# Half squared norms in the bias of the Gram copy, attention products copied by ScalarE, normalisation ahead of the low part of value tile 0

## What was changed

- The half norms are no longer spread and added by TensorE. ScalarE's copy of the distance Gram becomes two activations of 128 x 256 with minus the half norms of their rows as a bias; `symmetrise` transposes that copy onto the bank. The diagonal squares are taken from the PSUM bank instead of from the copy, `spread` of kind 1 and the four L552 transposes leave, and the copy waits for the half norms (`half_ready`).
- ScalarE copies the two attention products to SBUF (`copy_agg`) instead of the spread reciprocal sums, and VectorE multiplies these copies by the spread sums in PSUM.
- On VectorE `norm_shift` and `normalise` stand ahead of the low part of value tile 0, and `gauss_start` stands earlier. On TensorE the distance matrix's `symmetrise` goes behind `values_head` of tile 0 (middle slots) or behind `transpose_x` (seam slots). On ScalarE, in seam slots, the Gram copy goes behind `normalise`, and `split_xt` ahead of the high part of value tile 1.

```diff
@@ -510,7 +510,7 @@
             def symmetrise(s, j, l, kind):
-                pe.wait_ge(gram_copied[s], j * 4 + (2 * l + kind + 1))
+                pe.wait_ge(gram_copied[s], j * 6 + (3 * l + 2 * kind + 1))
                 bank, half = halves(psum[s][:, (3, 1)[kind], :]), halves(M[s][:, (1, 3)[kind], :])
                 for n in range(NT):
                     for m in range(NT):
...
             def norm_rows(s, j, l, values_in_bank=True):
-                pe.wait_ge(mat_ready[s], j * 4 + (2 * l + 1))
+                pe.wait_ge(mat_ready[s], j * 2 + (l + 1))
                 if values_in_bank:
                     pe.wait_ge(vl_ready[s], j * 4 + (2 * l + 1))
                 for t in range(NT):
                     last = flip(psum[s][:, 0, t * P:(t + 1) * P], squares(M[s][:, 2, :])[:, t, :])
                 last.then_inc(bc_done[s], 1)
-                pe.wait_ge(mat_ready[s], j * 4 + (2 * l + 2))
-                for n in range(NT):
-                    for t in range(NT):
-                        last = mm(halves(psum[s][:, 1, :])[:, n, t * P:(t + 1) * P],
-                                  squares(M[s][:, 2, :])[:, NT + t, :], ident[:], is_transpose=True,
-                                  start=False, stop=(n == NT - 1 and t == NT - 1), skip_group_check=True)
-                last.then_inc(dist_done[s], 1)
...
@@ -633,8 +626,8 @@
                 gram(s, js, l, 1)
                 symmetrise(s, js, l, 0)
                 layer2(r, jr)
+                values_head(s, l, 0)
                 symmetrise(s, js, l, 1)
-                values_head(s, l, 0)
                 values_tail(s, l, 0)
                 values_head(s, l, 1)
                 transpose_x(r, jr, 1)
@@ -673,12 +666,12 @@
                     sum_rows(r, jn)
                 symmetrise(s, js, l, 0)
                 values_head(s, l, 0)
-                symmetrise(s, js, l, 1)
                 values_tail(s, l, 0)
                 values_head(s, l, 1)
                 values_tail(s, l, 1)
                 if jn is not None:
                     transpose_x(r, jn, 0)
+                symmetrise(s, js, l, 1)
...
-            def sum_row(s, j):
-                act.wait_ge(rb_done[s], j + 1)
-                run(M[s][:, 0, :], psum[s][:, 1, :]).then_inc(rrow_ready[s], 1)
+            def copy_agg(s, j):
+                for o, bank in enumerate((3, 0)):
+                    if o == 0:
+                        act.wait_ge(att_sum[s], j * 3 + 3)
+                    else:
+                        act.wait_ge(s_done[s], j + 1)
+                    act.wait_ge(agg_done[s], j * 2 + (o + 1))
+                    run(M[s][:, 1 + o, :], psum[s][:, bank, :]).then_inc(agg_copied[s], 1)
...
             def copy_gram(s, j, l, kind):
                 act.wait_ge(gram_done[s], j * 4 + (2 * l + kind + 1))
-                run(M[s][:, (1, 3)[kind], :], psum[s][:, (3, 1)[kind], :]).then_inc(gram_copied[s], 1)
+                if kind == 0:
+                    run(M[s][:, 1, :], psum[s][:, 3, :]).then_inc(gram_copied[s], 1)
+                    return
+                act.wait_ge(half_ready[s], j * 2 + (l + 1))
+                for n in range(NT):
+                    run(halves(M[s][:, 3, :])[:, n, :], halves(psum[s][:, 1, :])[:, n, :], ACT.Identity,
+                        bias=rnq[s][:, 1, n:n + 1]).then_inc(gram_copied[s], 1)
...
             def gauss(s, j, l):
-                act.wait_ge(dist_done[s], j * 2 + (l + 1))
+                act.wait_ge(sym_done[s], j * 4 + (2 * l + 2))
                 for n in range(NT):
                     run(halves(M[s][:, 1, :])[:, n, :], halves(psum[s][:, 1, :])[:, n, :], ACT.Exp,
                         scale=inv_s2[l][:], bias=gbias[s][:, n:n + 1]).then_inc(gauss_ready[s], 1)
...
@@ -958,16 +962,16 @@
                 if jn is not None:
                     shift_x(r, jn)
                 if jn is not None:
-                    sum_row(r, jn)
-                copy_gram(s, js, l, 1)
+                    copy_agg(r, jn)
                 if jn is None:
                     last_normalise(r, jr)
                 split_v(s, js, l, 0)
                 if jn is not None:
                     normalise(r, jn, 0)
+                copy_gram(s, js, l, 1)
+                if jn is not None:
+                    split_xt(r, jn, 0)
                 split_v(s, js, l, 1)
-                if jn is not None:
-                    split_xt(r, jn, 0)
...
             def scale_agg(s, j):
-                dve.wait_ge(rrow_ready[s], j + 1)
-                for o, bank in enumerate((3, 0)):
-                    dve.wait_ge(agg_done[s], j * 2 + (o + 1))
-                    tt(M[s][:, 1 + o, :], psum[s][:, bank, :], M[s][:, 0, :],
+                dve.wait_ge(rb_done[s], j + 1)
+                for o in range(NT):
+                    dve.wait_ge(agg_copied[s], j * 2 + (o + 1))
+                    tt(M[s][:, 1 + o, :], psum[s][:, 1, :], M[s][:, 1 + o, :],
                        ALU.mult).then_inc(scaled_ready[s], 1)
...
-            def spread(s, kind):
-                nc.vector.tensor_copy(
-                    squares(M[s][:, 2, :])[:, NT * kind:NT * (kind + 1), :],
-                    rnq[s][:, kind, :].unsqueeze(2).to_broadcast([P, NT, P])).then_inc(mat_ready[s], 1)
-
             def squares_l(s, j, l):
-                dve.wait_ge(gram_copied[s], j * 4 + (2 * l + 1))
+                dve.wait_ge(gram_copied[s], j * 6 + (3 * l + 1))
...
             def spread_l(s, j, l):
                 dve.wait_ge(rn_ready[s], j * 2 + (l + 1))
-                spread(s, 0)
+                nc.vector.tensor_copy(
+                    squares(M[s][:, 2, :])[:, 0:NT, :],
+                    rnq[s][:, 0, :].unsqueeze(2).to_broadcast([P, NT, P])).then_inc(mat_ready[s], 1)
...
             def gauss_start(s, j, l):
-                dve.wait_ge(gram_copied[s], j * 4 + (2 * l + 2))
+                dve.wait_ge(gram_done[s], j * 4 + (2 * l + 2))
                 for n in range(NT):
                     ins = nc.vector.tensor_tensor_reduce(
-                        squares(M[s][:, 2, :])[:, 2 + n, :], M[s][:, 3, n * (nodes + P):n * (nodes + P) + P], ident[:],
+                        squares(M[s][:, 2, :])[:, 2 + n, :], psum[s][:, 1, n * (nodes + P):n * (nodes + P) + P], ident[:],
                         2.0, 0.0, ALU.mult, ALU.add, diag[s][:, 1, n:n + 1])
                 own(s, j, ins)
                 ts(gbias[s][:], diag[s][:, 1, :], -0.5, inv_s2[l][:], ALU.mult, ALU.mult)
-                own(s, j, ts(rnq[s][:, 1, :], diag[s][:, 1, :], -0.5, None, ALU.mult))
-                spread(s, 1)
+                ts(rnq[s][:, 1, :], diag[s][:, 1, :], -0.5, None, ALU.mult).then_inc(half_ready[s], 1)
...
                 split_x2(r, jr)
+                gauss_start(s, js, l)
                 spread_l(s, js, l)
-                gauss_start(s, js, l)
                 norm_stats(r, jr, 2)
                 norm_var(r, jr, 2)
-                split_v(s, js, l, 0)
                 norm_shift(r, jr, 2)
                 normalise(r, jr, 2)
+                split_v(s, js, l, 0)
                 cosine_start(s, js, l)
                 split_xt(r, jr, 1)
@@ -1461,8 +1461,8 @@
                 split_z(s, j, 1, 1, 1)
                 last_norm_shift(r, j)
                 squares_l(s, j, 1)
+                gauss_start(s, j, 1)
                 spread_l(s, j, 1)
-                gauss_start(s, j, 1)
                 cosine_start(s, j, 1)
                 kernel_rows(s, j, 1)
```

More of the change, by code:

```diff
@@ L171, in gnn_stack @@
         rb_done = sems("rb_done")
-        rrow_ready = sems("rrow_ready")
+        agg_copied = sems("agg_copied")
         scaled_ready = sems("scaled_ready")
@@ L200, in gnn_stack @@
         bc_done = sems("bc_done")
-        dist_done = sems("dist_done")
+        half_ready = sems("half_ready")
         masked_ready = sems("masked_ready")
@@ L911, in start @@
                 prepare(6)
-                sum_row(0, 0)
+                copy_agg(0, 0)
                 mirror(6)
@@ L967, in seam_slot @@
                     normalise(r, jn, 0)
-                split_v(s, js, l, 1)
+                copy_gram(s, js, l, 1)
                 if jn is not None:
                     split_xt(r, jn, 0)
+                split_v(s, js, l, 1)
             def last_slot(s, j, r):
```

## The computation

```python
z_l = einsum('bnd,ed->bne', h, W_lang)
z_g = einsum('bnd,ed->bne', h, W_grav)
v = einsum('bnd,ed->bne', h, W_V)
zn = z_l / maximum(norm(z_l, axis=-1, keepdims=True), EPS)
A_l = maximum(einsum('bnd,bmd->bnm', zn, zn), 0.0) * not_eye
sq = sum(z_g * z_g, axis=-1, keepdims=True)
d2 = maximum(sq + swapaxes(sq, -1, -2) - 2.0 * einsum('bnd,bmd->bnm', z_g, z_g), 0.0)
A_g = exp(-d2 / (2.0 * sigma * sigma)) * not_eye
K = w_l * rows_normalised(A_l * mask) + (1.0 - w_l) * rows_normalised(A_g * mask)
out = einsum('bnd,ed->bne', einsum('bnm,bmd->bnd', K, v), W_O)
x = layernorm(x + out)
```

## Where the time went without the edit

| | |
|---|---|
| median of the runs | 2030.36 us (2030.22 to 2030.42, 3 runs) |
| the profiled execution | 2030.99 us, of which its span 2029.2 us |
| TensorE | busy 2000.1 us (99%), 13308 matmuls and transposes |
| VectorE | busy 1664.5 us (82%) |
| ScalarE | busy 1054.2 us (52%) |
| GpSimd | busy 149.4 us (7%) |
| moved by DMA | 44.67 MB, mean 22 GB/s |

### One profiled run, no edit

The page is one execution under the profiler, slowest core; times in us unless marked ns, Lnnn a source line. Parts: engine busy times, 40 slices in busy tenths (PEclk is TensorE's granted clock), DMA queues, the critical chain, the costliest instruction groups (busy, mean ns, idle before and its releaser), DMA issues.

```text
span 2029.2 us, 34335 instructions
## 1 busy us (share of the span) xinstructions
PE 2000.1 (99%) x13308; PEld 1809.8 (89%) x13308; DVE 1664.5 (82%) x4431; ACT 1054.2 (52%) x1964; POOL 149.4 (7%) x199
## 2 busy tenths in 40 slices
PE   7999999999999999999999999999999999999998
PEld 6889999989989989999989988988999998998987
DVE  5677878888788888878888787888878888887886
ACT  5545546455554645546455554645545454554643
POOL 0000010100001000010100001000010100001010
PEclk9999999999999999999999999999999999999999
DMA  4100010000001000010000001000000000001000
GB/s 146 52 11 12 1 42 1 12 32 12 32 1 42 1 11 32 1 42 1 31 13 11 32 1 42 1 11 32 12 32 1 32 11 11 32 1 43 1 11 32
DMA packets 23667, 44.67 MB, mean 22 GB/s; under 512 B 2640, under 2 KB 2896, under 8 KB 23504
## 3 DMA queue, kind: packets, MB, share of 16 engines
q1 hardware_dynamic: 23504, 42.48, 6.2%
HBM read 25.70 MB, written 16.78 MB: 21 GB/s over the span
## 4 chain that ended last, share of the span: by engine, by line
PE 94%; DVE 4%; ACT 1%; issue 1%; DMA 0%; SPq 0%; POOLq 0%; POOL 0%; DVEq 0%; ACTq 0%
PE psum L505 12%; PE psum L490 12%; PE psum L341 11%; PE psum L349 8%; PE psum L479 8%; PE psum L480 8%; PE psum L431 6%; PE psum L538 5%; PE psum L345 5%; PE psum L532 4%; PE psum L531 4%; PE psum L435 3%; PE psum L517 3%; PE psum L587 1%; PE psum L594 1%; PE psum L588 1%
## 5 line engine op out<-in xcount | busy, mean ns | idle before, releaser
L1024 DVE TENSOR_TENSOR zs<-psum,zs 128x512 fp32r<-128x512 f32 (+1 forms) x456 | 265.6, 609 | 84.8 <-ACT zs L724 81.4
L724 ACT ACTIVATE zs<-psum 128x512 fp32r<-128x512 f32 (+1 forms) x456 | 233.3, 535 | 163.5 <-PE psum L490 107.0
L505 PE MATMUL psum<-xs,zs 128*128 128x256 f32 x2048 | 268.3, 284 | 0.0
L505 PEld LDWEIGHTS psum<-xs,zs 128*128 128x128 f32 x2048 | 256.1, 191 | 2.4
L724 ACT ACTIVATE vs<-psum 128x512 fp32r<-128x512 f32 x128 | 75.9, 593 | 270.1 <-PE psum L538 268.0
L349 PE MATMUL psum<-ident,full 128*128 128x128 f32 x1348 | 188.5, 276 | 10.2 <-DMA full<-in_L_gnn_wk_dram 5.0
L349 PEld LDWEIGHTS psum<-ident,full 128*128 128x128 f32 x1348 | 150.7, 141 | 47.4 <-DVE full L1118 31.7
L724 ACT ACTIVATE full<-psum 128x512 f32<-128x512 f32 x160 | 91.7, 593 | 157.6 <-PE psum L349 109.4
L431 PE MATMUL psum<-vs,zs 128*128 128x512 f32 x512 | 141.5, 398 | 1.6 <-ACT vs L724 1.6
L341 PE MATMUL psum<-vs,zs 128*128 128x512 f32 x512 | 139.0, 393 | 1.1 <-DVE vs L1024 1.1
L1100 DVE BATCH_NORM_STATS2 stats<-full 128x6 f32<-128x512 f32 x192 | 129.8, 690 | 4.4
(11 more groups left out here) (210 smaller groups left out, 5135.4 us busy)
## 6 DMA issues: line engine op xcount, KB each, us to landing
full<-in_x_dram SPq DMA_DIRECT2D x32, 512.0 KB, 4.1
out_dram<-full SPq DMA_DIRECT2D x31, 512.0 KB, 3.0
full<-in_L_gnn_W_lang_dram SPq DMA_DIRECT2D x2, 1024.0 KB, 5.3
full<-in_L_gnn_W_grav_dram SPq DMA_DIRECT2D x2, 1024.0 KB, 6.8
full<-in_L_gnn_W_O_dram SPq DMA_DIRECT2D x2, 1024.0 KB, 5.6
full<-in_L_gnn_W_V_dram SPq DMA_DIRECT2D x2, 1024.0 KB, 5.1
out_dram<-full SPq DMA_DIRECT2D x2, 256.0 KB, 2.0
full<-in_adj_dram SPq DMA_DIRECT2D x1, 256.0 KB, 2.6
```

What stands on the lines that cost most here:

```text
L505: last = mm(halves(bank)[:, n, :], y[:, e, n * P:(n + 1) * P], HTH[s][:, e, :], start=(y is ZH[s][kind] and e == 0 and n == 0), stop=(y is ...
L724: return nc.scalar.activation(dst, src, func, **kw)
L1024: return tt(dst, src, plain(hi), ALU.subtract)
```

## Forecast, written ahead of the run

TensorE was taken to bound the middle slots, a chain through VectorE and ScalarE the seams. Savings of 12.0, 9.0, 0, 6.1 and 1.2 less 0.3 sum to 28.0 us, from 2030.36 to 2002.4; range 1994 to 2014.

## Measured

Faster: a run takes 1.3% less time than it did.

The changed kernel takes 2003.64 us (median of 4 runs, 2002.56 to 2004.09), and the kernel before, run beside it, 2030.29 us. The ratio is 0.9868, with a 95% interval of 0.9855 to 0.9881: 26.7 us faster. The forecast was 2002.4, its range 1994 to 2014. The profiled execution took 2002.56 us, of which the span is 2000.7.

What follows compares the result with a forecast made beforehand.

Steps and rivals of the forecast that it cites:

- Middle slot, 0.75: Before another middle slot: waits of 0.28 and 0.12 us at the transposes of x and 0.36 of L552 transposes go.
- Middle slot into a seam, 0.60: Middle slot leading into a seam: 0.15 us charged for the adjacency product waiting on ScalarE's queue, 0.60 saved.
- Scaling 0.63 sooner: In a seam, scaling starts when the row sums stand in PSUM, 0.63 us sooner, without waiting for ScalarE's row copy.
- the two copies of the products cost nothing: Seam: two 0.59 us copies lie within ScalarE's 3.53 us wait; without that cover they would cost 1.1.
- Biased copy, 0.47 each and 0.83 for the pair: ScalarE's two biased Gram copies: 0.83 us for the pair (0.36 + 0.47), with bounds 0.65 and 1.02.
- Seam into a middle slot, 0.38: Seam's end: the next projection starts at 972.30 instead of 972.68, 0.38 us saved, 6.1 over 16 seams.
- Seam into a seam, 0: ScalarE's queue from normalisation to adjacency product: 0.54 + 0.19 - 0.72 = 0.01 us, so nothing saved in 15 seams.
- VectorE's reads from PSUM, nothing added: Diagonal squares read from PSUM add nothing; by the skill's access costs, 31 x 0.13 = 4 us against the change.
- The ends: Into the last slot 0.75 plus 0.43 for its own transposes, 1.2 us; the start's extra ScalarE copy, -0.3.
- The first: Rival: middle-slot waits stay and seams give nothing; 12 us won, 2018; chance 0.09 for 2014 to 2026.
- The second: Rival: nothing is late in the seam, each of 31 gains 0.95; 54 us, 1976; chance 0.06 for below 1994.
- The third: Rival: slower, ScalarE's queue at the seam's end bounds; each microsecond beyond the pair's 0.83 costs 31 us; chance 0.04.

Runs made afterwards that it cites:

- tile 3 first: Changed kernel with the adjacency product's tiles in the order 3, 1, 2, 0 instead of 1, 2, 0, 3: 1997.09 us.
- the row copy put back: Changed kernel with ScalarE again copying the spread reciprocal rows, and VectorE multiplying the attention products in PSUM by that copy: 2021.93 us.

## Looking back

### Why the prediction was right, step by step

- **Middle slot, 0.75: measured 0.81.** The mechanism holds: both waits went, and nothing took their place. Its two terms were each off. The transposes are worth 0.44, not 0.36 (four put back cost 0.44; with the new order on both sides it is 26.37 against 25.93): the prediction counted from L552's first start, but the two transposes ahead of them also take less when no more follow, 0.13 instead of 0.21. The order is worth 0.31 to 0.37, not 0.40: the eight transposes take 0.79 where nothing waits, and not the 0.72 of 8 x 0.09. 0.06 too little in each of 32 slots is 1.9 us.
- **Middle slot into a seam, 0.60: measured 0.81 - 0.37 = 0.44.** The stall at the adjacency product behind ScalarE's queue was put at 0.15. The product comes 0.28 later than before, and the sums' transposes 0.37 later. With tile 3 first, where the product no longer waits, the sums come at 25.33 instead of 25.57, and before the change at 25.19. So 0.24 of the 0.37 is that wait. The other 0.14 has no term in the prediction; VectorE copies the keys there at 6.90, where it was 6.46 before, but whether that is the cause was not tested. The term was too small by 0.22, in 15 places 3.3 us.
- **Scaling 0.63 sooner: measured 0.63** in each seam, by the row copy put back. That the two copies of the products cost nothing also holds: in the seam above the scaling is released by TensorE's transposes (0.98 <- L349), and not by ScalarE.
- **Biased copy, 0.47 each and 0.83 for the pair: measured 0.465 and 0.82 to 0.84.** The group of the changed kernel by line and shape, answering to the shapes in the earlier trace rows:

```profile
L717 ACT ACTIVATE full<-psum,rnq 128x256 f32<-128x256 f32 x128 | 53.1, 465 | 58.7 <-DVE rnq L1279 58.7
```

- **Seam into a middle slot, 0.38: measured 0.39 to 0.40**, from the sums' transposes to the next projection (8.60 before, 8.20 now, as medians). **Seam into a seam, 0: measured 0.02 to 0.03**, the same win at the end less the 0.37 at the beginning of the next. From ScalarE's normalisation to the next adjacency product it is 5.10 now (923.41 on ScalarE to 928.51 on TensorE), as 4.57 + 0.72 - 0.19 has it, though the 0.19 of waiting stands in no row that the prediction names.
- **VectorE's reads from PSUM, nothing added.** The group of the diagonal squares in the kernel before, from SBUF, and in the changed kernel, from PSUM:

```profile
L1273 DVE CUSTOM_DVE_ANT_0 full<-full,ident 128x128 f32<-128x128 f32 x128 | 31.8, 285 | 0.1
```

```profile
L1274 DVE CUSTOM_DVE_ANT_0 full<-psum,ident 128x128 f32<-128x128 f32 x128 | 31.7, 285 | 0.6 <-PE psum L505 0.6
```

  Both are 285 ns. By the Trainium skill (Perfetto Trace Analysis, Optimizing Scalar/DVE Operations), where an access costs VectorE about 60 ns on SBUF and 125 on PSUM, the second would be longer; these rows don't show it, and so the 4 us that the prediction set beside its sum are not there either.
- **The ends.** From the last slot's start on it is 0.47 shorter (0.43 in the sum). The first seam is 0.39 shorter, as a seam into a middle slot. The first projection starts 1.05 sooner, but across all kernels here it lies between 90.66 and 91.85 us with no relation to their edits, so I don't put that down to the change; the 0.3 that the sum took off for the start can't be seen in that scatter. Without the 1.05 the two profiled executions would differ by 27.4 us instead of 28.4 (2030.99 and 2002.56). The medians differ by 26.7, and the sum had 28.0.
- **The rivals.** The first fell, since no wait is left in the middle slot. The second fell: TensorE stops in the seam at the symmetrisation and at the adjacency product, the places that the prediction named. The third is a matter of degree: its slope is right (0.28 of seam for 0.27 of queue), but the copy's pair was 0.83 and not 1.7. Without the second part of the change and the middle slot's new order, the same queue does eat the gain, at 2032.47 us.

The seam's account is two large entries that nearly cancel, 0.61 lost by the half norms and 0.63 won by the copies, and the prediction had both. Without the copies the change takes 2021.93 us, and this is outside the range. That the sum came so near is in part luck: the sum had 1.9 us too little in the middle slots and 3.3 us too much where they lead into a seam, which partly offset each other.

### What to carry to other kernels

When most slots are bound by one engine and some by a chain, price each kind of slot by itself: here the transposes taken off the busiest engine were worth their full time in one kind, and in the other less than the work that took their place on another engine cost. A step moved into an in-order queue at the end of a chain cost its queue time in every seam, though that engine was idle for nearly half of the span. When two entries of a stretch cancel, look for the next edit along that chain: here issuing four transposes sooner and changing a tile order, which cost nothing, brought about half as much again as the whole change (12.7 us beside 26.7).

### What the runs showed of the hardware

A few transposes behind a long run of matmuls did not cost in proportion to their number here: two held TensorE for 0.13 us to the next matmul's start, six for 0.58 (eight transposes of x in a row, 0.79). So the distance between two starts inside such a run is not what taking a part of it away brings: four transposes were 0.36 by their starts in the record and 0.44 in the slot's length.
